# Attention and experts: product rows six partitions apart in the stacks, row maxima issued by ScalarE

**Profile.** One profiled execution on the slowest core, in us unless ns is written; L12 is line 12 of the kernel. 1 busy time (PEld: TensorE's weight loads), 2 busy tenths in 40 slices (PEclk: granted clock), 3 DMA queues, 4 the chain that ended last, 5 costly groups with the idle time before them and its releaser, 6 DMA issues. The chain is left out here.

```text
span 2436.5 us, 50244 instructions
## 1 busy us (share of the span) xinstructions
PE 1978.5 (81%) x17795; PEld 1664.9 (68%) x17795; DVE 1407.7 (58%) x3499; ACT 1155.1 (47%) x2049; POOL 649.8 (27%) x676
## 2 busy tenths in 40 slices
PE   3577867867878678678786888586999999999998
PEld 3456656655666566566665666465899898998997
DVE  6356655655666466566664666454656655655663
ACT  2244434544544355345443454343655546555553
POOL 3023322423333233333432333110221111112122
PEclk8588878988889789798897888786999999999999
DMA  9987866777667767776786667622222223223220
GB/s 245 230 178 153 151 144 153 155 147 142 158 147 146 152 157 151 144 152 156 151 153 142 155 149 126 132 81 69 90 95 101 89 72 121 86 67 122 71 90 32
DMA packets 203689, 320.11 MB, mean 131 GB/s; under 512 B 16966, under 2 KB 185535, under 8 KB 197392
## 3 DMA queue, kind: packets, MB, share of 16 engines
q1 hardware_dynamic: 191248, 286.32, 51.3%
q0 software_dynamic: 12288, 31.48, 5.6%
HBM read 201.04 MB, written 118.00 MB: 131 GB/s over the span
## 5 line engine op out<-in xcount | busy, mean ns | idle before, releaser
L625 DVE TENSOR_REDUCE M<-psS 128x4 f32<-128x512 f32 x512 | 350.4, 687 | 414.7 <-PE psS L1012 401.0
L539 ACT ACTIVATE PT<-psS,group_scale 128x512 f32<-128x512 f32 x512 | 344.1, 696 | 393.8 <-PE psS L995 390.7
L995 PE MATMUL psS<-Qs,Ks 99*128 99x128 bf16 x2048 | 220.9, 236 | 286.1 <-DMA Qs<-Mparts 279.1
L995 PEld LDWEIGHTS psS<-Qs,Ks 99*128 99x128 bf16 x2048 | 154.1, 106 | 331.0 <-issue 224.0
L422 POOL TENSOR_TENSOR parts<-deep,parts 128x512 bf16<-128x512 f32 x128 | 148.5, 1161 | 640.2 <-ACT parts L468 640.2
L1192 POOL DMA_INDIRECT out_dram<-yo,ids x128 | 134.4, 1050 | 634.3 <-DVE yo L1310 603.6
L1227 ACT ACTIVATE hf<-psH,bias 128x512 f32<-128x512 f32 x256 | 176.6, 690 | 263.6 <-PE psH L93 227.8
L91 PE MATMUL psY<-w_high,h_high 128*128 128x256 f32 x1024 | 288.7, 282 | 0.0
L92 PE MATMUL psY<-w_high,h_low 128*128 128x256 f32 x1024 | 286.4, 280 | 0.0
L93 PE MATMUL psY<-w_low,h_high 128*128 128x256 f32 x1024 | 285.9, 279 | 0.0
L1252 DVE TENSOR_TENSOR h_low<-hf,h_high 128x512 fp32r<-128x512 f32 x256 | 177.3, 692 | 149.1 <-ACT h_high L1230 149.1
(11 more groups left out here) (187 smaller groups left out, 4283.6 us busy)
## 6 DMA issues: line engine op xcount, KB each, us to landing
Qs<-qparts_dram SPq DMA_DIRECT2D x192, 256.0 KB, 9.5
qparts_dram<-parts SPq DMA_DIRECT2D x64, 384.0 KB, 5.4
kparts_dram<-parts SPq DMA_DIRECT2D x64, 384.0 KB, 2.8
Ks<-kparts_dram SPq DMA_DIRECT2D x32, 768.0 KB, 19.0
rows_dram<-empty_row SPq DMA_DIRECT2D x16, 1040.0 KB, 16.8
rows<-rows_dram SPq DMA_DIRECT2D x32, 520.0 KB, 3.7
wide<-in_x SPq DMA_DIRECT2D x32, 512.0 KB, 4.2
Ks<-kparts_dram SPq DMA_DIRECT2D x32, 512.0 KB, 20.6
```

What stands on the lines that cost most here:

```text
L539: nc.scalar.activation(PT[t % 2][:, 4 * k:4 * k + 4, :], psS2[k % 2][:], ACT.Exp, scale=group_scale[st.par(0)][:, t:t + 1]).then_inc(exp_d ...
L625: nc.vector.tensor_reduce(M[:, t, 4 * k:4 * k + 4], psS1[k % 2][:], AX_X, ALU.max).then_inc(max_done, 1)
L995: last = nc.tensor.matmul(psS2[k % 2][:, i, :], Ks[p][0:r, h, t * S:(t + 1) * S], Qs[p][0:r, h, t * S:(t + 1) * S], start=True, stop=True)
```

**Timings so far.**

| what | value |
|---|---|
| time, median of 2 runs | 2448.24 us (2437.4 to 2459.09) |
| time of the profiled execution, span | 2436.5 us |
| TensorE matmul busy | 1978.5 us, 81% |
| VectorE busy | 1407.7 us, 58% |
| ScalarE busy | 1155.1 us, 47% |
| hardware DMA queue q1 | 286.32 MB, 51.3% of 16 engines' span |
| DMA over the span | 131 GB/s |

**Computes.**

```python
x = x + cross_attention(layernorm(x), ctx, mask, Wq, Wk, Wv, Wo)   # x 128x128x256, ctx 128x128x192, 16 heads of 16
x = x + experts(layernorm(x), Wg, bg, W1, b1, W2, b2)              # 16 experts, capacity 1024, hidden 1024

# inside cross_attention
q = (x @ Wq).reshape(B, N, 16, 16).transpose(0, 2, 1, 3)
k = (context @ Wk).reshape(B, M, 16, 16).transpose(0, 2, 1, 3)
scores = jnp.einsum('bhid,bhjd->bhij', q, k) * scale
attn = jax.nn.softmax(jnp.where(mask, scores, max_neg), axis=-1)
out = (attn @ v) @ Wo
```

**Patch.** The 16 rows of product i lie at partitions i, i+6, ..., i+90 instead of 16i to 16i+15, in both stacks. Each product of Ks becomes a transfer of its own: a group's stack is 13 transfers instead of 10. The two transfers of the row maxima move from SyncE's stream to ScalarE's, between two of its copies.

```diff
+STACK = 16 * (2 * len(SLOTS) + 1)
...
+def slot_rows(stack, i):
+
+    return stack[i:KROWS:len(SLOTS), :, :]
...
                     for i, (a, b) in enumerate(SLOTS):
-                        sp.dma_start(Qs[p][i * HD:(i + 1) * HD, :, :],
-                                     dr["qparts"][p, a].rearrange("(d h) t -> d h t", h=H)).then_inc(stack_loaded[p], 16)
-                    for r0, n in ((0, 3), (3, 2), (5, 1)):
-                        sp.dma_start(Ks[p][r0 * HD:(r0 + n) * HD, :, :],
-                                     dr["kparts"][p, 0:n].rearrange("a (d h) t -> (a d) h t", h=H)).then_inc(stack_loaded[p], 16)
+                        sp.dma_start(slot_rows(Qs[p], i), dr["qparts"][p, a].rearrange("(d h) t -> d h t", h=H)).then_inc(stack_loaded[p], 16)
+                        sp.dma_start(slot_rows(Ks[p], i), dr["kparts"][p, b].rearrange("(d h) t -> d h t", h=H)).then_inc(stack_loaded[p], 16)
...
                 if st.has(0):
                     p = st.par(0)
-                    wait_apart(sp, mparts_ready, st.n(1, 0, 1))
-                    for i in range(2):
-                        sp.dma_start(Qs[p][KROWS + 1 + i:KROWS + 2 + i, :, :], Mparts[:, i, :]).then_inc(mrows_loaded[p], 16)
...
+            def load_maxima(st):
+                p = st.par(0)
+                wait_apart(act, mparts_ready, st.n(1, 0, 1))
+                for i in range(2):
+                    nc.scalar.dma_start(Qs[p][KROWS + 1 + i:KROWS + 2 + i, :, :], Mparts[:, i, :]).then_inc(mrows_loaded[p], 16)
...
                 if st.has(2):
                     high_of_x(st, 1)
+                if st.has(0):
+                    load_maxima(st)
                 if st.has(1):
                     keep_values(st, 1)
```

More of the change, by code:

```diff
@@ L337, in step @@
                                  row.rearrange("a (h t) -> a h t", h=1).broadcast_to([1, H, T])).then_inc(stack_loaded[p], 16)
-                if st.has(0):
-                    p = st.par(0)
-                    wait_apart(sp, mparts_ready, st.n(1, 0, 1))
-                    for i in range(2):
-                        sp.dma_start(Qs[p][KROWS + 1 + i:KROWS + 2 + i, :, :], Mparts[:, i, :]).then_inc(mrows_loaded[p], 16)
                 if st.has(0):
@@ L357, in step @@
                     if st.has(0):
-                        wait_apart(sp, stack_loaded[p], st.half(160, 0, 160))
+                        wait_apart(sp, stack_loaded[p], st.half(STACK, 0, STACK))
                     for i in range(2 * DC):
@@ L1002, in scores_by_query @@
                 if t == 0 and k == 0:
-                    pe.wait_ge(stack_loaded[st.par(1)], st.half(160, 1, 160))
+                    pe.wait_ge(stack_loaded[st.par(1)], st.half(STACK, 1, STACK))
                     pe.wait_ge(v_kept, st.n(2, 1, 2))
```

**After the run.** Change in run time: -11.3%.

The time fell from 2448.24 us to 2170.22 us (median of 2 runs, 2166.93 to 2173.5). The ratio is 0.8873, 95% interval 0.8768 to 0.8977. The profiled execution took 2166.93 us and spans 2165.1 us, 271.4 us less than the 2436.5 us before. The first matmul of the experts' hidden layer starts at 1405.7 us instead of 1678.5, and its last matmul starts 738.4 us later instead of 737.0, so the gain lies before it.

What follows compares the result with a forecast made beforehand. The prediction took TensorE's attention phase to be held by the stacks. A saving of 205 us in stack waits plus some 35 us of issue idling gave 2210 us from 2448.24, 8 in 10 between 2110 and 2390.

Steps and rivals of the forecast that it cites:

- The wait is for the stack, and narrow destinations make the stack slow: Attention phase: TensorE's 279.1 us wait comes from the stack, whose queries go to 16 adjacent partitions at 105 GB/s.
- Letting the maxima overtake the stack buys little alone: Attention phase: with the maxima on a second queue only, the query-side scores still wait for the stack; no size given.
- The sum: Attention phase: stack transfer from 24 to about 17.5 us, TensorE's wait from 9 to about 2.5 a group, 205 us saved.
- TensorE's idle time before the turning back: Issue idling before the attention output's transposes, 77.6 us: some 35 us should go with the shorter burst.
- The way to the other side: Stack transfer: piece size or DRAM side sets the rate, stack stays at 24 us, time about 2440 us; no separate chance.
- ScalarE's two issues off the path: Attention phase: issuing the maxima from ScalarE costs about 1.15 us a group, without lengthening the kernel.

**Why the prediction was right.**

The main cause of the gain is the spread of a transfer's destination rows over the partitions. The transfers are those of the stack: the next group's split queries and keys, about 3 MB a group, for which TensorE waits. With the rows put back to 16 adjacent partitions and everything else of the change kept, the kernel took 2575.43 us, above the 2437.04 us of the kernel before beside it. With the rows 6 apart and the maxima still issued by SyncE it took 2192.95 us, so the spread and the cut into 13 transfers are worth 244.1 us without the second queue; the cut alone, with adjacent rows, brought no gain. TensorE's waits for the stack and the maxima fell from 295.8 us to 56.1.

**The wait is for the stack, and narrow destinations make the stack slow: held.** The prediction read this from 105 GB/s while the engines were 0.90 busy, beside 298 GB/s for tiles of 128 partitions. That last stretch held packets of about 1 KB (1503 for 1.47 MB) that went partly to DRAM, so the two were not alike; the runs settle it. While the stack was transferred, a megabyte held the DMA engines for 138 engine-us (busy time summed over the 16 engines) before (the queries, 16 partitions) and 59 after; with rows two apart, over 31 partitions, it was 68, and the kernel took 2210.29 us. The keys of the kernel before, in 48, 32 and 16 adjacent partitions, took 73. The Trainium skill, SBUF — State Buffer, section "Door 1: The DMA port swizzle", says that DMA bandwidth goes by how many of 16 ports the partitions reach, and gives 104 GB/s for partitions 0 to 15 and 189 for 0 to 31. The trace agrees with the first (105 GB/s before) and is above the second: q1 alone moved 2.06 MB in 10 us, 206 GB/s, with rows two apart. An estimate by that page's port table gives 4 ports to 16 adjacent partitions, 8 to rows two apart and 13 or 14 to rows six apart; no run here tells ports from plain distance.

**Letting the maxima overtake the stack buys little alone, since the next pass waits for the stack: held, though the picture was too simple.** The second queue alone took 17.7 us off the kernel before (2419.33 us against 2437.04). The wait for the stack's last transfer rose from 16.7 to 56.6 us as foreseen, but that for the maxima fell only from 279.1 to 190.3 us: they did not overtake freely, and landed a median 11.0 us after issue where it was 17.2 before. The Trainium skill, DMA: Bandwidth & Descriptors, section "Queues, rings and completion order", says that each engine goes in turn between the queues that have work, at packet boundaries. No run here shows the turns themselves; the 11.0 us fit them but would fit other ways of sharing too. With the rows spread it was 7.6 us on SyncE's queue and 7.5 on ScalarE's.

**The sum: right in its terms, too small in one.** It put the wait at 9 us a group falling to about 2.5, 205 us in all (32 times 6.5 is 208), with the whole stack at the 180 GB/s seen while the keys went to up to 48 partitions: 17.5 us, against 15 us of work for TensorE. That 180 was the rate of all queues; the stack's own queue moved 1.29 MB from 888 to 896 us, 161 GB/s. Rows six apart reach 91 partitions, and in one group (741 to 751 us) the same queue moved 2.23 MB in 10 us, 223 GB/s, and it was done some 15 us after its first issue. The two stack waits are now 56.1 / 32 = 1.8 us a group, and 239.7 us went. TensorE's idle time before the turning back, for which the profile shows no wait ("issue"), was to fall by 35 us and fell by 34.7. The prediction gave no working for this figure, so that it fits so closely is luck; that the idling follows the burst is borne out, with 98.5 us of it with adjacent rows and 45.8 with spread rows and the maxima on SyncE. What the sum left out nearly cancels: TensorE's busy time fell by 15.9 us, at a mean granted clock of 0.938 instead of 0.888, and the two falls in waiting, 239.7 and 34.7, are 274.4 us; for the spans to differ by 271.4 us, the other idle time must have risen by 18.9. Part of that is seen (the wait for VectorE's low half of the attention output went from 4.7 to 10.9 us); that the stack had hidden it before is a reading. The forecast of 2210 us was 40 us too high.

**The way to the other side, a rate set by the size of the pieces or by the DRAM side, is refuted.** With adjacent rows and with rows two apart, the DRAM reads, their order and their cut are those of the changed kernel; only the partitions differ, and the times are 2575.43 and 2210.29 us against 2170.22.

**ScalarE's two issues off the path: nothing in the trace speaks against it.** They take 1.15 us in one group (at 744.57 us), and ScalarE still idles 148.5 us of the run for TensorE's scores (390.7 before). No run tells their cost on ScalarE from what the second queue gives: issued by SyncE instead, with all else kept, the kernel took 2192.95 us.

The parts do not add exactly: 244.1 us without the second queue and 17.7 us by the queue alone, beside 278.0 us between the medians of the first comparison, whose kernel before was at 2448.24 us, and 266.8 us against the 2437.04 us of the later runs. Which of the two bases holds for the full change was not measured again.

**What to carry to other kernels.**

A DMA share near 1 beside few GB/s is a reason to look at the destination: here, with packets of 16 KB and the same DRAM reads, the partitions written to decided it. Look at which partitions a run of transfers fills at a time; if an axis is only summed over, as the contraction rows of a matmul are, its order is free, and the rows of each transfer can be spread over the partitions; here the score matmuls kept their median of 219 ns. Moving a small urgent transfer to a second queue was worth 17.7 us while the first queue's narrow transfers held the engines, against 244.1 us for widening those transfers.

**What the runs showed that was not expected.**

- A narrow burst slows what is beside it. The scattered rows that GpSimd sends to DRAM landed a median 19.4 us after issue before, 22.1 us with adjacent rows and the second queue, and 9.0 us after the change (7.5 with rows two apart), although nothing of their own was changed. In the program SyncE's load of the next residual rows waits for such rows of two groups earlier; what this is worth was not measured.
- Cutting the keys into six transfers, in turn with the queries, is a loss while the rows lie side by side: 2575.43 us against 2419.33 us with the keys in three transfers behind the queries, both with the maxima on ScalarE.
- A strided destination is dearer to issue: a median 0.59 us each after the change against 0.42 us for the same twelve product transfers with adjacent rows. In one group the 13 issues end after 8.3 us and the transfers after some 15, so this is hidden.
- A wait costs the clock too. With the rows adjacent, TensorE did nothing from 749 to 759 us, and the granted clock fell from 1.00 (2.4 GHz) to 0.50 (1.2 GHz) and stayed there while work resumed; in a group after the change, from 741 to 756 us, it stays at 1.00. The stretches with adjacent rows (columns: length, busy us of TensorE's matmuls and weight loads, VectorE, ScalarE and GpSimd, granted clock, DMA share, GB/s):

```profile
744.00:749.00 5.00, 4.25 (x21) 2.94 (x19) 3.57 (x11) 2.31 (x5) 1.72 (x4) 1.00 0.97 114
749.00:754.00 5.00, 0.00 (x0) 0.00 (x0) 0.66 (x1) 0.00 (x0) 0.83 (x1) 0.81 1.02 149
754.00:759.00 5.00, 0.00 (x0) 0.00 (x0) 0.00 (x0) 0.00 (x0) 0.00 (x0) 0.50 1.07 143
759.00:764.00 5.00, 0.60 (x4) 0.34 (x4) 0.00 (x0) 1.19 (x2) 1.15 (x1) 0.50 0.63 81
764.00:769.00 5.00, 4.36 (x22) 3.46 (x23) 2.15 (x6) 1.05 (x2) 0.00 (x0) 0.50 0.58 143
```
